# A two-block graph network on one core: the vector engine's order of work in the first edge loop

## The diff under test

On DVE the step is put in another order. The products of tables and transposes, one instruction before and after each of which stood the other two, now stand apart, with parts of the first products with y between them (`turned`, `dotted`, `crossed` are the old `products_with_y` in three parts). The join of the gathered rows stands right after the logits, ahead of the values. The instructions that did `hv` and `ha` in two halves of two tiles do all four at once, for which banks 5 and 6 are one tensor. On PE the tables stand ahead of the segment sums, and on ACT the table copies stand ahead of the copies of the sums, and the store of the rows ahead of the copies of the second transposes. SP loads the segment borders (`cut`) a group later, on a semaphore of their own. The prologue has a few semaphores fewer, and one small load moves from GpSimd's queue to SP's.

```diff
+        banks = [ctx.enter_context(nc.psum_tensor(f"bank{i}", [P, 512], F32)) for i in range(5)]
+        pair = ctx.enter_context(nc.psum_tensor("bank5_6", [P, 1024], F32))
+        banks += [pair[:, 0:512], pair[:, 512:1024], ctx.enter_context(nc.psum_tensor("bank7", [P, 512], F32))]
...
+        logits_T = pair[0:16, 896:1024]
...
+                    if front:
+                        f = g.back(1)
+                        hold(sp, maxed, f.n - 3)
+                        hold(sp, cut_in[f.slot % 2], f.cuts())
+                        sp.dma_start(cut[f.slot][:, :], edge_cut[bass.ds(f.n, 1)].squeeze(0))\
+                            .then_inc(cut_in[f.slot % 2], 16)
...
-                    hold(sp, maxed, n - 3)
-                    sp.dma_start(cut[s][:, :], edge_cut[at].squeeze(0)).then_inc(big_in[s], 16)
...
-                def products_with_y(st, f, tmp, y, dup_sem, dup_at, last_sem):
+                def turned(f, tmp, y, dup_sem, dup_at):
                     a = ch.link(dve.tensor_tensor(comp(tmp[0], 0), comp(f, S), yx(y, 1), ALU.mult))
                     dve.wait_ge(dup_sem, dup_at)
-                    b = ch.link(dve.tensor_tensor(comp(tmp[1], 0), comp(f, S + C), yx(y, 3), ALU.mult))
+                    ch.link(dve.tensor_tensor(comp(tmp[1], 0), comp(f, S + C), yx(y, 3), ALU.mult))
+                    return a
+
+                def dotted(st, f, tmp, y, a):
+
                     ch.wait(a)
-                    dot = st[:, :, 32:64]
-                    a = ch.link(dve.tensor_tensor(dot, tmp[0][:, :, 0:C], tmp[0][:, :, C:2 * C], ALU.add))
-                    c = ch.link(dve.tensor_tensor(comp(tmp[2], 0), comp(f, S + 2 * C), yx(y, 2), ALU.mult))
+                    a = ch.link(dve.tensor_tensor(st[:, :, 32:64], tmp[0][:, :, 0:C], tmp[0][:, :, C:2 * C], ALU.add))
+                    return a, ch.link(dve.tensor_tensor(comp(tmp[2], 0), comp(f, S + 2 * C), yx(y, 2), ALU.mult))
+
+                def crossed(st, tmp, a, c, last_sem):
+
                     ch.wait(a)
-                    ch.link(dve.tensor_tensor(dot, dot, tmp[0][:, :, 2 * C:V], ALU.add))
+                    ch.link(dve.tensor_tensor(st[:, :, 32:64], st[:, :, 32:64], tmp[0][:, :, 2 * C:V], ALU.add))
                     ch.wait(c)
                     dve.tensor_tensor(st[:, :, 96:288].rearrange("p t (x c) -> p t x c", c=2 * C)[:, :, :, 0:C],
                                       comp(tmp[1], 0), comp(tmp[2], 0), ALU.subtract).then_inc(last_sem, 1)
-                def gated_values(m):
-
-                    q, y = m.slot % 2, late_Y[m.slot]
-                    dve.wait_ge(stage1_out, 4 * (m.n + 1))
-
-                    a = ch.link(dve.scalar_tensor_tensor(out=lg[:, :, :], in0=av[q][:, :, 0:AL], scalar=0.0,
-                                                         in1=rep(wt("adot"), 1, TG), op0=ALU.max, op1=ALU.mult))
-                    b = ch.link(dve.tensor_tensor(comp(vlin, 0), rep(av[q][:, :, AV0:AV1], 2, 3), yx(y, 1), ALU.mult))
-                    need(dve, diffed, m.n - 1)
-                    ch.wait(a)
-                    dve.tensor_reduce(a_e[q][:, :], lg[:, :, :].rearrange("p t (h c) -> p (t h) c", h=H), AX,
-                                      ALU.add).then_inc(logit, 1)
-                    ch.wait(b)
-                    b = ch.link(dve.tensor_tensor(vlin[:, :, :], vlin[:, :, :], av[q][:, :, AL:AV0], ALU.add))
-                    dve.wait_ge(gated, m.n + 1)
-                    need(dve, staged2, m.n)
-                    need(dve, scaled2, m.n)
-                    ch.wait(b)
-                    dve.tensor_tensor(comp(feat2, S), comp(vlin, 0), rep(gate[:, :, :], 2, 3), ALU.mult)\
-                        .then_inc(v2_done, 1)
-
-                def half(t, q, y, b):
-
-                    ts2, o = slice(2 * b, 2 * b + 2), banks[5 + b][:, 0:384].rearrange("p (t c) -> p t c", t=2)
-                    dve.wait_ge(stage2, 2 * t.n + (b + 1))
-                    a = ch.link(dve.tensor_tensor(
-                        hv[:, ts2, :].rearrange("p t (x c) -> p t x c", c=C), rep(o[:, :, D:192], 2, 3),
-                        rep(y[:, ts2, 1:4], 3, C), ALU.mult))
-                    ch.link(dve.tensor_tensor(
-                        ha[q][:, ts2, 0:S].rearrange("p t (h c) -> p t h c", h=H),
-                        o[:, :, 0:64].rearrange("p t (h c) -> p t h c", h=H),
-                        rep(ha[q][:, ts2, D:D + H], 3, 16), ALU.mult))
-                    ch.wait(a)
-                    return ch.link(dve.tensor_tensor(hv[:, ts2, :], hv[:, ts2, :], o[:, :, S:D], ALU.add))
+                def product_of(f, k, r):
+
+                    dve.wait_ge(staged1_T, 3 * f.n + (k + 1))
+                    dve.wait_ge(table_out, 3 * f.n + (k + 1))
+                    dve.tensor_tensor(prods[k][0:r, :], tabs[k][0:r, :], banks[k][0:r, :], ALU.mult)\
+                        .then_inc(product, 1)
                 def step(g, early, front, mid, tail):
                     f, m, t = (g.back(k) for k in (1, 2, 3))
                     if mid:
-                        gated_values(m)
+
+                        qm, ym = m.slot % 2, late_Y[m.slot]
+                        dve.wait_ge(stage1_out, 4 * (m.n + 1))
+                        a = ch.link(dve.scalar_tensor_tensor(out=lg[:, :, :], in0=av[qm][:, :, 0:AL], scalar=0.0,
+                                                             in1=rep(wt("adot"), 1, TG), op0=ALU.max, op1=ALU.mult))
+                        need(dve, diffed, m.n - 1)
+                        ch.wait(a)
+                        dve.tensor_reduce(a_e[qm][:, :], lg[:, :, :].rearrange("p t (h c) -> p (t h) c", h=H), AX,
+                                          ALU.add).then_inc(logit, 1)
                     if early:
                         s, n = g.slot, g.n
-                        dve.wait_ge(big_in[s], g.loads(80))
                         dve.wait_ge(small_in[s], g.loads(16))
+                        both = feat[s][:, :, 0:D]
+                        dve.wait_ge(gathered[s], g.base * 32 + 128)
+                        dve.tensor_tensor(both, both, feat_d[s][:, :, :], ALU.add).then_inc(joined, 1)
+                    if mid:
+
+                        b = ch.link(dve.tensor_tensor(comp(vlin, 0), rep(av[qm][:, :, AV0:AV1], 2, 3), yx(ym, 1),
+                                                      ALU.mult))
+                        ch.wait(b)
+                        b = ch.link(dve.tensor_tensor(vlin[:, :, :], vlin[:, :, :], av[qm][:, :, AL:AV0], ALU.add))
+                        dve.wait_ge(gated, m.n + 1)
+                        need(dve, staged2, m.n)
+                        need(dve, scaled2, m.n)
+                        ch.wait(b)
+                        dve.tensor_tensor(comp(feat2, S), comp(vlin, 0), rep(gate[:, :, :], 2, 3), ALU.mult)\
+                            .then_inc(v2_done, 1)
+                    if early:
+
+                        dve.wait_ge(big_in[s], g.loads(64))
                         need(dve, agg, 2 * (n - 3))
                         dve.tensor_tensor(eq[s][:, :, :], drow[s][:, :].rearrange("p (t e) -> p t e", t=TG),
                                           rep(idx[s][:, 4:8], 2, P), ALU.is_equal).then_inc(eq_made, 1)
-                        both = feat[s][:, :, 0:D]
-                        dve.wait_ge(gathered[s], g.base * 32 + 128)
-                        dve.tensor_tensor(both, both, feat_d[s][:, :, :], ALU.add).then_inc(joined, 1)
                     if front:
-                        for k, (c, r) in enumerate(BLOCKS):
-
-                            dve.wait_ge(staged1_T, 3 * f.n + (k + 1))
-                            dve.wait_ge(table_out, 3 * f.n + (k + 1))
-                            if k == 0:
-                                need(dve, stage1, 4 * f.n)
-                            dve.tensor_tensor(prods[k][0:r, :], tabs[k][0:r, :], banks[k][0:r, :], ALU.mult)\
-                                .then_inc(product, 1)
+                        need(dve, stage1, 4 * f.n)
+                        product_of(f, 0, V)
+                    if early:
+
+                        dve.wait_ge(joined, n + 1)
+                        need(dve, staged1_T, 3 * n)
+                        need(dve, staged1, n)
+                        a1 = turned(feat[s], tmp[0:3], Y[s], v_dup, 2 * (n + 1))
+                    if front:
+                        product_of(f, 1, P)
+                    if early:
+                        a1, c1 = dotted(stg[0], feat[s], tmp[0:3], Y[s], a1)
+                    if front:
+                        product_of(f, 2, P)
                     if tail:
                         y, q = late_Y[t.slot], t.slot % 2
                         dve.wait_ge(max_T, t.n + 1)
@@ -821,35 +837,43 @@
                         dve.tensor_tensor(diff[:, :], a_e[q][:, :], banks[7][:, 328:344], ALU.subtract)\
                             .then_inc(diffed, 1)
                     if early:
-                        dve.wait_ge(joined, n + 1)
```

(112 more changed lines are left out.)

## What the kernel has to compute

```python
s_n, v_n = _equiv_layernorm(s, v, gamma_s, beta_s, gamma_v)
msg_s = (s_n @ Ws_src)[src] + (s_n @ Ws_dst)[dst]
msg_v = einsum(v_n, Wv_src)[src] + einsum(v_n, Wv_dst)[dst]
w1 = rbf @ W_rbf                                  # the "tables": per-edge weights
m1_s, m1_v = _cg_tp(msg_s, msg_v, y0, y1, w1[...])   # s*y0, dot(v,y1), s*y1, v*y0, cross(v,y1)
a = sum(leaky_relu(m1_s @ W_alpha) * alpha_dot)   # 4 heads
amax = segment_max(a, dst); ex = exp(a - amax[dst])
val_s = m1_s @ Ws_val
val_v = einsum(m1_v, Wv_val) * sigmoid(val_s @ Wg)
m2_s, m2_v = _cg_tp(sigmoid(val_s), val_v, y0, y1, w2...)
h = [m2_s @ Ws_vlin, einsum(m2_v, Wv_vlin)]
agg = segment_sum(alpha * h, dst)                 # alpha = ex / its segment sum
```

## Where the time went without the edit

| | us |
|---|---|
| median of 3 timed runs | 9411.09 (9406.95 to 9412.80) |
| the profiled execution, its own time | 9401.46 |
| its span | 9399.6 |
| DVE busy over the span | 8056.3 (86%) |
| PE busy | 7772.2 (83%) |
| ACT busy | 6312.3 (67%) |
| GpSimd busy | 6280.0 (67%) |
| in 3000 to 4000 us: PE, DVE, ACT, POOL busy | 878.68, 985.75, 841.56, 722.19 |
| in 2500 to 3500 us: GpSimd waiting for the index load, for DVE's join L807 | 49.3, 48.1 |

### One profiled run, no edit

The page is one execution under the profiler, slowest core; times in us unless marked ns, Lnnn a source line. Parts: engine busy times, 40 slices in busy tenths (PEclk is TensorE's granted clock), DMA queues, the critical chain, the costliest instruction groups (busy, mean ns, idle before and its releaser), DMA issues. The chain is left out here.

```text
span 9399.6 us, 210359 instructions
## 1 busy us (share of the span) xinstructions
PE 7772.2 (83%) x45667; PEld 6077.6 (65%) x45667; DVE 8056.3 (86%) x20388; ACT 6312.3 (67%) x18922; POOL 6280.0 (67%) x5685
## 2 busy tenths in 40 slices
PE   0738888888888888888888888589899999999945
PEld 0528788787887787787878878444455555555535
DVE  3449999999999999999999999655688888888845
ACT  2428888888888888888888888422466666666621
POOL 0477777777777777777777777352577777777756
PEclk9999999999999999999999999755799999999977
DMA  5324444444444444444444444311476666677643
GB/s 174 120 71 114 110 112 110 110 112 110 111 111 110 111 111 110 112 111 110 113 109 110 112 110 111 101 52 38 145 227 221 224 222 226 225 227 226 226 129 96
DMA packets 973559, 1267.05 MB, mean 135 GB/s; under 512 B 256323, under 2 KB 713094, under 8 KB 971462
## 3 DMA queue, kind: packets, MB, share of 16 engines
q0 software_dynamic: 268480, 460.88, 20.1%
q10 hardware_dynamic: 342912, 472.92, 14.3%
q1 hardware_dynamic: 362118, 332.69, 12.2%
HBM read 735.00 MB, written 530.81 MB: 135 GB/s over the span
## 5 line engine op out<-in xcount | busy, mean ns | idle before, releaser
L715 POOL DMA_INDIRECT feat<-src_table,e_pack x1664 | 1997.5, 1200 | 973.6 <-issue 454.8
L1591 POOL DMA_INDIRECT m_gs<-conv_table,m_pack x1664 | 1776.8, 1068 | 709.5 <-issue 522.2
L715 POOL DMA_INDIRECT feat_d<-dst_table,e_pack x1664 | 1838.2, 1105 | 507.2 <-issue 506.3
L1665 ACT ACTIVATE m_orow<-bank 128x384 f32<-128x384 f32 x1664 | 816.6, 491 | 775.6 <-PE bank L1716 765.7
L1716 PE MATMUL bank<-m_mid,m_eq 128*128 128x384 f32 x3328 | 1267.6, 527 | 0.0
L1041 PE MATMUL bank<-ident,stg 128*128 128x128 f32 (+1 forms) x4992 | 741.8, 307 | 280.0 <-DVE stg L755 280.0
L934 ACT ACTIVATE st<-bank 128x512 f32<-128x512 f32 (+1 forms) x1248 | 670.2, 592 | 437.8 <-PE bank L1041 391.9
L1716 PEld LDWEIGHTS bank<-m_mid,m_eq 128*128 128x128 f32 x3328 | 636.5, 201 | 466.7 <-issue 168.9
L963 PE MATMUL bank<-ha,eq 128*128 128x164 f32 x3328 | 618.0, 333 | 350.4 <-issue 347.9
L1041 PEld LDWEIGHTS bank<-ident,stg 128*128 128x128 f32 (+1 forms) x4992 | 631.5, 153 | 384.1 <-DVE stg L755 380.1
L1024 PE MATMUL bank<-W,prods 96*128 96x168 f32 x3328 | 862.5, 341 | 8.4 <-issue 7.1
(11 more groups left out here) (308 smaller groups left out, 20768.2 us busy)
## 6 DMA issues: line engine op xcount, KB each, us to landing
agg<-m_orow ACTq DMA_DIRECT2D x832, 384.0 KB
agg<-orow ACTq DMA_DIRECT2D x416, 336.0 KB
e_drow<-in_dst_flat SPq DMA_DIRECT2D x416, 256.0 KB
e_xs<-rbf_parts SPq DMA_DIRECT2D x832, 48.0 KB
m_xs<-rbf_parts SPq DMA_DIRECT2D x832, 48.0 KB
feat<-src_table,e_pack POOLq DMA_INDIRECT x1664
feat_d<-dst_table,e_pack POOLq DMA_INDIRECT x1664
m_gs<-conv_table,m_pack POOLq DMA_INDIRECT x1664
```

The lines of the kernel that those rows point to most:

```text
L715: pool.indirect_dma_start(out=out[:, j, 0:D], out_offset=None, in_=table, in_offset=bass.IndirectOffsetOnAxis(ap=idx[s][:, col + j:col + j ...
L1591: pool.indirect_dma_start(out=gs[s][:, j, :], out_offset=None, in_=conv_table, in_offset=bass.IndirectOffsetOnAxis(ap=idx[s][:, j:j + 1], ...
L1665: act.activation(orow[q][:, :, j, :], banks[3 + j][:, 0:AGG1].rearrange("p (h c) -> p h c", h=2), ACT.Copy)\
```

## On the chip

The edit cost 3.7% of the run time.

The changed kernel takes 9769.67 us (median of 6 runs, 9758.91 to 9773.88) against 9413.44 us of the kernel before (9406.95 to 9433.28) on the same chip. The ratio is 1.0374, with a 95% interval of 1.0361 to 1.0388: 356 us more. The profiled execution took 9770.28 us, its span is 9768.5 us.

The account below looks back on a forecast made before the run. The prediction took DVE to bound the first edge loop, 12.66 us a step; its own step hardly changes, new waits make it 12.85, 0.19 x 416 = 79 us more. It gave 9490 us, range 9340 to 9610.

Parts of the forecast that it names:

- a ring of waits: First edge loop, from `ha` through PE and ACT to DVE's first product: a new loop of waits, 0.1 to 0.5 us a step.
- DVE's own step hardly changes: DVE, first edge loop: merged instructions save 0.27 us, results needed right away cost some back; net 0.05 us less, or 12.6.
- PE and ACT need 4.5 to 4.9 us from `ha`'s end, the store's issue may add 0.3, and DVE comes after 4.4: From `ha`'s end to DVE's first product: PE's way 4.5 to 4.9 us, ACT's queue maybe 0.3 more, DVE there in 4.4.
- So DVE waits 0.1 to 0.5 us in each step: DVE ahead of its first product, waiting for PE's first transposes: 0.1 to 0.5 us in every step.
- the step of 12.85 us: First edge loop: likeliest step 12.85 us against 12.66 before; 0.19 x 416 = 79 us more.
- 9.5 us of DVE's waits for the transposes in 79 steps: DVE's rare waits for PE's transposes before the change: could also go, 0.12 us a step.
- The strongest way to the other side: PE and ACT overlap better, no wait forms, old transpose waits go: step 12.5 us, kernel 9345 us; chance of faster 0.3.

Follow-up runs that it names:

- the four kernels tried without a fill: The changed kernel with store last; PE's and ACT's order of before; later DVE wait; store last and later wait: 9759.67, 9770.47, 9769.35, 9758.40 us.

## Review

### Why the prediction had the right direction and the wrong size

The prediction was: slower, by a ring of waits that the new order closes, 9490 us, at most 9610. Measured: 9769.67.

**The main cause.** The change puts DVE's making of `ha` (what PE needs for the segment sums) nearly last in the step, with 4.5 us of DVE work between its end and the first product that needs PE's next transposes. PE and ACT need 4.8 us for that way, 0.7 of them because ACT issues the store ahead of the copy that PE's transposes wait for, so DVE waits for PE in every step: 0.3 us at that first product of tables and transposes and 0.3 us at the next instruction, the first product with y. A plain step takes 13.4 us instead of 12.67. And in one step of five TensorE's clock is at 1.2 GHz for tables and sums; the way then takes 6.0 us, the wait at the first product is about 1.5 us and the step 14.6. Before the change DVE came to that product 6.09 us after `ha`'s end and the transposes were done after 5.23, so the way had 0.86 us of slack. (All these are medians over the steps from 1000 to 5900 us.)

With five unused matmuls a step added on PE, so that the granted clock stayed at 1.00, all steps of the changed kernel took 13.4 us and it took 9670 us. So the ring costs 0.74 us a step, some 308 us in 416 steps. The falls of the clock cost some 96 us more (13.64 less 13.41 us a step); before the change they cost some 58 (12.81 less 12.67). That is 346 of the 356 us. Moving only the four instructions that make `hv` and `ha` back to an early place took the kernel to 9576 us and its plain step back to 12.67; what it still loses lies in 11 of 76 steps that take 16.2 to 16.6 us at the lower clock.

**DVE's own step hardly changes.** Right. The forecast was 12.6 us; with the waits removed the plain step was 12.62 us.

**PE and ACT need 4.5 to 4.9 us from `ha`'s end, the store's issue may add 0.3, and DVE comes after 4.4.** The wait at the first product came out as counted, 0.29 us, but partly by luck, as two terms were off in opposite directions. With only the store put back behind ACT's copies of the second transposes, the transposes were done 4.08 us after `ha`'s end, less than the 4.5, and DVE didn't wait in a plain step. With the store in its new place they were done after 4.77: it adds 0.69 us and not 0.3. DVE came after 4.52. The 6.1 us of before was right (6.09), but it was held against DVE's work alone: the slack of the way was 0.86 us.

**The step that failed: "So DVE waits 0.1 to 0.5 us in each step", and the step of 12.85 us.** This term was mis-sized: DVE waits 0.6 us in a plain step, and that step is 13.4 us long, 0.74 more than before, where the forecast had 0.19 more. First, I saw one wait and there are two: ahead of the first product with y DVE waits for all three blocks of the transposes, since the sum made from that product writes where they read. That is 0.30 us. Moving only this wait to just ahead of the sum gave plain steps of 13.0. Second, an instruction that has to wait doesn't overlap the one before it: the first product with y started 0.60 us after the product with tables where it needn't wait, though that product lasts 0.68. That is 0.08 us each time. Idle 0.32 and 0.30, overlap 0.16, on 12.62 make 13.40.

**The step that was missing: the clock.** The prediction took PE's durations at 2.4 GHz for all steps and the step of before for 12.66 us throughout. The mean of before was 12.81, since the clock fell before the change too, and 9.5 us of DVE's waits for the transposes in 79 steps, read as something that might go, were that. One such fall in the kernel before: the row of a stretch ahead of it and of the stretch itself (PE busy, then clock), and the wait at the first product that followed:

```profile
2541.00:2553.50 12.50, 10.71 (x86) 1.00 0.45 119
2554.40:2557.60 3.20, 3.13 (x14) 0.50 0.30 78
```

```profile
2558.96 1.88 DVE L815 TENSOR_TENSOR prods<-tabs,bank 96x512 f32<-96x512 f32 x3 [0.65 <-PE bank L986]
```

In the changed kernel a fall costs 1.2 us and not 0.8, as the ring has no slack to take it up.

**What shortening the ring brought.** Shorter plain steps, and no time. With the store behind the copies, or the second wait later, or both, the plain step fell to 12.6 to 13.0 us and the kernel stayed at 9758 to 9770: the clock was then low in 37 to 58 of 73 steps instead of 14. In all of these PE stood idle 1.55 us ahead of the tables. That filling this stretch ends the falls is shown: with 1.6 to 2.4 us of unused matmuls there the kernel without the ring's waits (store behind the copies and the second wait later) went from 9758 to 9477 and 9468 us, with 2 long steps and none. That more idle time on PE gives more falls isn't shown: in the kernel without the ring's waits PE no longer stands idle for 0.62 us a step ahead of the first transposes, and yet its clock fell in four times as many steps as in the changed one. And in the kernel before, 76 of 100 falls began while PE was at work on sums or second transposes. What decides how often the clock falls, and why the four kernels tried without a fill, with plain steps of 12.6 to 13.0 us, come to the same mean step of 13.65 to 13.66, stays open.

The Trainium skill, "TensorE: Matmul & The Clock Gate" (section "Part 1: The HAM clock gate (the "warmup" mystery)"), has the direction of the fill: "the default state is throttled, and activity releases the throttle". By that, keeping PE busy holds the clock up, and the traces agree for the fill, with 1.00 instead of 0.90. They also show that the amount of work doesn't settle it: without the fill, the changed kernel and the one without the ring's waits ran 6223 and 6237 matmul instructions in the same 1000 us, at a mean granted clock of 0.97 and 0.90.

**The strongest way to the other side** (PE and ACT overlap better, 9345 us) didn't come about: even with the waits gone the step was 12.62 us and not 12.5, and no kernel was under 9468 us.

### What to carry to other kernels

In a software pipeline, follow the way from each late result through the other engines back to the first instruction of its own engine that needs them, and compare it with the work in between; the slack left there, not the busy share, says whether a new order is free. Count that way at TensorE's lower clock as well: the way of the kernel before had 0.86 us of slack, a fall of the clock made it 1.56 us longer, and DVE then waited 0.65. And measure the time after removing a wait, not only the step: here the plain steps got shorter and the clock fell more often. A wait that guards a write belongs right ahead of the write, not ahead of the block of instructions that ends in it; here that took the plain step from 13.4 to 13.0 us, though not the time.

### What the runs showed that I had not expected

- The granted clock fell to 1.2 GHz in the midst of a loop in which PE was busy 88% of the time before the change and 83% after it. In the changed kernel all 72 falls from 1000 to 5900 us began in the idle stretch ahead of the tables, and in the one shown tables and sums then took 1.49 and 2.15 us instead of 0.82 and 1.28; in the kernel before, 76 of 100 falls began while PE was at work.
- Unused matmuls made a kernel faster: 9758.40 us without, 9468.43 with sixteen more matmul instructions a step.
- Four kernels whose plain steps were 12.6, 12.8, 12.6 to 12.9 and 13.0 us all had a mean step of 13.65 to 13.66 us, and the changed one, with 13.4, had 13.64. No run here shows why.
